# Feed-forward of a four-stage kernel: repeated-column constants, a later x rounding, and the residual added on VectorE

### What is the reference?

```
def fp4_quant_dequant(x):                      # blocks of 16 along the last dim
    xb = x.reshape(..., n // 16, 16)
    scale = maximum(max(abs(xb), -1) / 6.0, 1e-12)
    xn = xb / scale
    idx = searchsorted(MID, abs(xn))           # nearest of 0, .5, 1, 1.5, 2, 3, 4, 6
    return GRID[idx] * sign(xn) * scale

fp4_linear(x, w) = fp4_quant_dequant(x) @ fp4_quant_dequant(w).T

h   = silu(fp4_linear(x, w_gate)) * fp4_linear(x, w_up)      # 352 wide
out = layernorm(x + fp4_linear(h, w_down))
```

### What was edited?

Three things. The two constants of `fp4_scales` (1e-12 and a factor just below 1) become one column each, read with step zero along the row, in place of full rows. In VectorE's order, x's steps 2 to 4 are spread over the second and third product, and steps 5 and 6, on which GpSimd's `x_round` waits, stand behind `h_scale`. The identity matmul that put x into `ps_d` is gone; VectorE adds x to `ps_d` into a new buffer `res`, from which the statistics and the normalization read, and TensorE's next `down` waits for that add in place of the normalization.

```diff
 def fp4_scales(nc, dve, done, base, q, blocks, x, limits, i=0, steps=range(7)):
         if step == 1:
-            v.scalar_tensor_tensor(scale[:], amax[:], 1.0 / 6.0, limits[:, 0, 0:blocks], ALU.mult, ALU.max).then_inc(done, 1)
+            v.scalar_tensor_tensor(scale[:], amax[:], 1.0 / 6.0, limits[:, 0:1].to_broadcast([P, blocks]), ALU.mult, ALU.max).then_inc(done, 1)
...
         if step == 3:
-            v.tensor_tensor(inv[:], inv[:], limits[:, 1, 0:blocks], ALU.mult).then_inc(done, 1)
+            v.tensor_tensor(inv[:], inv[:], limits[:, 1:2].to_broadcast([P, blocks]), ALU.mult).then_inc(done, 1)
...
-        limits = sb("limits", [P, 2, HB_])
+        limits = sb("limits", [P, 2])
+        res = sb("res_f", [P, QT, D])
...
-                        nc.scalar.activation(y[:, par, t], ps_d[:, t * D:(t + 1) * D], ACT.Identity, scale=rstd[:, 1, t:t + 1],
+                        nc.scalar.activation(y[:, par, t], res[:, t], ACT.Identity, scale=rstd[:, 1, t:t + 1],
...
                 def statistics(r):
                     dve.wait_ge(down_ps, r + 1)
+                    after(dve, y_ok, r * QT)
+                    nc.vector.tensor_tensor(res[:], ps_d[:].rearrange("p (t d) -> p t d", d=D),
+                                            x_all[:, r * QT:(r + 1) * QT, :], ALU.add).then_inc(f_chain, 1)
+                    dve.wait_ge(f_chain, 2 * r + 1)
                     for t in range(QT):
-                        last = nc.vector.bn_stats(stats[:, t], ps_d[:, t * D:(t + 1) * D])
+                        last = nc.vector.bn_stats(stats[:, t], res[:, t])
                     last.then_inc(f_chain, 1)
-                    dve.wait_ge(f_chain, r + 1)
+                    dve.wait_ge(f_chain, 2 * r + 2)
...
                         for t in range(QT):
                             product(r, t)
                             if exists(r + 2):
-                                x_measure(r + 2, (range(0, 2), range(2, 5), range(5, 7), ())[t])
+                                x_measure(r + 2, (range(0, 2), range(2, 4), range(4, 5), ())[t])
                         h_measure(r, par, range(0, 1))
                     if exists(r - 1):
                         h_scale(r - 1, 1 - par)
+                    if exists(r + 2) and exists(r):
+                        x_measure(r + 2, range(5, 7))
                     if exists(r - 2):
                         statistics(r - 2)
...
                 def down(r):
-                    after(pe, y_ok, r * QT)
-                    nc.tensor.matmul(ps_d[:], ident[:], x_all[:, r * QT:(r + 1) * QT, :].rearrange("p t d -> p (t d)"), start=True, stop=False)
                     pe.wait_ge(hT_ok, 3 * (r + 1))
+                    after(pe, f_chain, 2 * (r - 1) + 1)
                     for t in range(QT):
                         for c, (a, n) in enumerate(FC3):
                             last = nc.tensor.matmul(ps_d[:, t * D:(t + 1) * D], h_hatT[0:n, c, t * P:(t + 1) * P], downT[0:n, c],
-                                                    start=False, stop=(t == QT - 1 and c == 2))
+                                                    start=(c == 0), stop=(c == 2))
```

More of the change, by code:

```diff
@@ L1692, in _ @@
                 make_identity(nc, ident, ident_ok)
-                nc.gpsimd.memset(limits[:, 0], 1e-12).then_inc(limits_ok, 1)
-                nc.gpsimd.memset(limits[:, 1], HALF_ULP_DOWN).then_inc(limits_ok, 1)
+                nc.gpsimd.memset(limits[:, 0:1], 1e-12).then_inc(limits_ok, 1)
+                nc.gpsimd.memset(limits[:, 1:2], HALF_ULP_DOWN).then_inc(limits_ok, 1)
                 nc.gpsimd.memset(w_raw[:], 0.0).then_inc(w_zeroed, 1)
```

### What does the profiler show before the change?

How to read it: one execution, slowest core, us unless ns; L and a number is a source line. 1 busy time by engine, 2 the same in 40 slices (tenths; PEclk the granted TensorE clock), 3 DMA queues, 4 the chain that set the end, 5 groups by cost and what they waited for, 6 DMA issues and landing times. The chain is left out here.

```text
span 2732.2 us, 63453 instructions
## 1 busy us (share of the span) xinstructions
PE 2211.0 (81%) x22909; PEld 1512.9 (55%) x22909; DVE 2042.6 (75%) x4695; ACT 1833.1 (67%) x5049; POOL 1586.0 (58%) x1218
## 2 busy tenths in 40 slices
PE   6999999999999998299326788788788788547776
PEld 4666666666666666299314555555555555325554
DVE  5777777777777773256736788888888888779995
ACT  5888888888888884056218888888888888512232
POOL 3444334444443341455525788888878878847775
PEclk9999999999999997599758899899899899857878
DMA  3000000000000004033228888888878888500000
GB/s 88 15 15 14 14 14 16 14 16 15 14 14 14 15 11 145 31 96 96 77 76 169 168 160 159 169 159 162 163 154 166 164 159 161 103 8 12 16 15 21
DMA packets 308708, 211.63 MB, mean 77 GB/s; under 512 B 89506, under 2 KB 303043, under 8 KB 308419
## 3 DMA queue, kind: packets, MB, share of 16 engines
q1 hardware_dynamic: 304322, 199.45, 35.3%
q0 software_dynamic: 4096, 8.40, 1.1%
HBM read 171.58 MB, written 36.18 MB: 76 GB/s over the span
## 5 line engine op out<-in xcount | busy, mean ns | idle before, releaser
L1203 POOL TENSOR_TENSOR hs<-hs,c_rep 128x1024 f32<-128x1024 f32 x256 | 602.1, 2361 | 144.5 <-DVE hs L1396 144.5
L1396 DVE TENSOR_TENSOR_SCAN hs<-decay,ps_bx 128x1024 f32<-128x1024 f32 x256 | 582.1, 2277 | 94.8 <-ACT decay L1324 48.7
L284 ACT ACTIVATE probs<-neg_s,neg_max 128x256 f32<-128x256 f32 x1024 | 511.9, 503 | 62.7 <-DVE neg_max L366 62.3
L366 DVE CUSTOM_DVE_ANT_0 neg_s<-clipped,ps_rel 128x256 f32<-128x256 f32 x1024 | 369.0, 416 | 172.6 <-DVE clipped L355 143.8
L1324 ACT ACTIVATE decay<-rep,a_sb 128x255 f32<-128x255 f32 x1024 | 431.0, 497 | 37.6 <-DMA rep<-d_dram 35.3
L292 ACT COPY probsT<-ps_T 128x512 f32<-128x512 f32 x512 | 295.0, 576 | 144.0 <-PE ps_T L490 144.0
L355 DVE TENSOR_SCALAR clipped<-ps_qk 128x1024 f32<-128x1024 f32 x256 | 312.2, 1220 | 70.5 <-PE ps_qk L466 65.4
L1516 PE MATMUL ps_bx<-ident_s,w_bx 128*128 128x128 f32 x2048 | 287.1, 284 | 56.8 <-DVE hs L1396 45.9
L1516 PEld LDWEIGHTS ps_bx<-ident_s,w_bx 128*128 128x128 f32 x2048 | 226.6, 144 | 171.4 <-issue 82.5
L466 PE MATMUL ps_qk<-kT,q_blk 64*128 64x256 f32 x2048 | 292.0, 404 | 3.3 <-POOL q_blk L193 1.8
L1462 PE MATMUL ps_as<-xT_s,w_conv 128*128 128x256 f32 x512 | 179.5, 513 | 131.7 <-ACT xT_s L1266 131.7
(11 more groups left out here) (247 smaller groups left out, 3951.5 us busy)
## 6 DMA issues: line engine op xcount, KB each, us to landing
rep<-d_dram SPq DMA_DIRECT2D x512, 256.0 KB, 7.6
q_c<-q_dram SPq DMA_DIRECT2D x512, 8.0 KB
d_dram<-delta SPq DMA_DIRECT2D x32, 256.0 KB, 3.9
rows_by_expert<-zero_rows SPq DMA_DIRECT2D x20, 256.0 KB, 3.9
rows<-rows_by_expert SPq DMA_DIRECT2D x20, 256.0 KB, 3.0
outputs_by_expert<-y_st SPq DMA_DIRECT2D x20, 256.0 KB
w_all<-in_moe_packed_w SPq DMA_DIRECT2D x1, 4624.0 KB, 14.4
x_st<-in_attn_x SPq DMA_DIRECT2D x32, 128.0 KB, 2.1
```

The costliest lines, as they stand in the source:

```text
L284: last = nc.scalar.activation(probs[:, u % 2, n], neg_s[:, u % 2, n], ACT.Exp, scale=-1.0, bias=neg_max[:, u % 2, n:n + 1], accum_out=row_ ...
L366: last = nc.vector.tensor_tensor_reduce(out=neg_s[:, u % 2, n], in0=clipped[:, u % 4, hh, c], in1=ps_rel[:, c, hh], scale=-1.0, scalar=3.0 ...
L1203: nc.gpsimd.tensor_tensor(hs[:, g % HB], hs[:, g % HB], c_rep[:, q % 3].unsqueeze(1).to_broadcast([P, CT, L]), ALU.mult).then_inc(prod_ok, 1)
L1396: nc.vector.tensor_tensor_scan(hs[:, g % HB].rearrange("p j t -> p (j t)"), decay[:, g % 4].rearrange("p j t -> p (j t)"), ps_bx[:, g % 2] ...
```

### How long did it take before?

| | |
|---|---|
| time, median of 3 runs | 2737.38 us (2732.67 to 2737.52) |
| profiled execution | 2733.9 us, span 2732.2 us |
| feed-forward in the span | about 2425 to 2732 us |
| busy from 2500 to 2550 us | VectorE 48.5, GpSimd 37.4, TensorE 34.7, ScalarE 14.2 us |
| granted TensorE clock there | 0.80 |

### Faster or slower?

The edit hardly moved the run time (+0.50%).

The kernel after takes 2747.85 us (median of 6 runs, 2746.14 to 2749.80) against 2734.74 us before (6 runs): ratio 1.0050, 95% interval 1.0037 to 1.0063. It is 13 us slower. The profiled execution took 2746.14 us with a span of 2744.4 us. The granted TensorE clock over the whole execution is 0.891, and 0.892 before. From 2437 to 2706 us it is 0.77, and 0.79 before, but there VectorE sits idle for TensorE for 0.8 us in all, and 6.7 us before, so this clock does not explain the longer rounds.

The account below looks back on a forecast made before the run. VectorE, with hardly any idle time, sets the sixteen rounds of about 18.5 us. Per round -0.55 + 0.65 + 1.0 = +1.1 us, over 16 rounds +17, rounded down to +15 for overlap: 2752 us, range 2703 to 2766.

Parts of the forecast that it names:

- a repeated column would not free the two x steps: VectorE's two-input 128x32 steps, 2.17 and 2.52 us: their roughly 4 us of waiting per round for GpSimd probably stays.
- one reading path: VectorE's two x steps wait for GpSimd's h rounding passes as if both needed one reading path; roughly 4 us per round.
- scaling h would win 0.55 us: h_hat on VectorE, 2.17 us beside GpSimd's x rounding against 1.62 us for its shape; moving x's rounding behind saves 0.55 us.
- x's three GpSimd passes would then hold up two small h steps by 0.5 us each: GpSimd's x passes, about 1.26 us each, beside VectorE's two small h steps: these wait some 0.5 us each.
- the residual add on VectorE costs 0.65 us: VectorE's new add costs about 0.65 us, by 412 ns for half the columns; TensorE's identity product goes but does not limit.
- the next h rounding on GpSimd would be pushed back: On GpSimd, x's moved passes push back the inverse deviation and with it the next h rounding; no size given.
- the costs simply add over 16 rounds: Feed-forward rounds: -0.55 + 0.65 + 1.0 = +1.1 us each, 16 rounds +17 us, rounded down to +15 for overlap.
- The chance of 0.40 for a faster kernel: Whole kernel: faster by over 0.2% given 0.40, within 0.2% 0.12, slower 0.48.
- 2703 us as the low end: Whole kernel: lower end of the forecast range of 2703 to 2766 us.

### Why was the prediction right?

It forecast 2752 us, and the kernel takes 2747.85 us, 13 us or 0.50% slower than before (interval 0.37 to 0.63%). The main cause: VectorE sets the round (busy 259.8 of the 269 us from 2437 to 2706 us, 253.5 before), and the change lengthens it from 18.55 to 19.45 us, by a residual add of 0.72 us and by 0.86 us of new waiting for GpSimd in two small steps of h's quantization (its scale and its factor just below 1), against 0.56 us won at the scaling of h and 0.12 us at all other steps. The repeated column, the one part that could have paid for this, wins nothing: with full rows the round is 19.45 us too.

- **That a repeated column would not free the two x steps: right, and shown.** The prediction took them to wait for GpSimd's rounding passes as if both needed one reading path, step zero or not. That image was the author's and no run shows such a path; the runs show how long the steps last and when they end. After the change the steps still last 2.23 and 2.51 us (medians) and end with the GpSimd pass beside them. With full rows put back in place of the columns the medians move by 2 ns at most and the round stays at 19.45 us. With both steps replaced by a reciprocal, which has one input and leaves out the floor and the factors, they take 0.35 us inside a GpSimd pass, the round falls to 16.76 us and the kernel to 2710.98 us. So in these runs the wait of these steps goes with their second input in SBUF, full row or single column. A reciprocal is another operation as well; but a product of two tensors, which is the operation of the factor step, took 0.46 us inside the same pass with one of its inputs in PSUM, so a product did not wait there for being a product.
- Having one input in SBUF did not by itself spare an operation the wait. In the first round of the kernel after, VectorE's exponent step of h (`qh_magic<-qh_xn`, a tensor_scalar with one input, in SBUF) took 1.63 us beside GpSimd's third x pass, against 0.89 us in the middle rounds.
- **That scaling h would win 0.55 us once x's rounding moves behind it: right.** It went from 2.17 to 1.62 us.
- **That x's three GpSimd passes would then hold up two small h steps by 0.5 us each: right in kind, the split was wrong.** The scale step grew by 0.74 us and the factor step by 0.12 us, 0.86 us instead of 1.0. Each ended 0.10 us after the pass that was under way when it started, so the position within a pass decided: begun 0.41 us into a pass the scale step took 0.96 us, begun 0.22 us before the end of one (with the residual back on TensorE) 0.32 us. An even split had no ground. The length of a pass was also not what its source gives: 3.17 us for 1408 columns is 1.15 us for 512 in proportion, not 1.26; the passes took 1.27, 1.27 and 1.06 us.
- **That the residual add on VectorE costs 0.65 us and TensorE's saved product gives nothing back: nearly right.** The add takes 0.68 us, 0.72 us until the next operation starts. With x's rounding put back in its old place and the add kept, the rounds were 19.25 us, +0.70, and the kernel took 2742.78 us.
- **That the next h rounding on GpSimd would be pushed back: hardly.** GpSimd starts it 0.17 us after VectorE's first product of the round, against 0.11 us in a round of the kernel before in which VectorE did not wait for that product. The inverse deviation itself did move back, from 3.46 to 6.20 us after the start of h's scaling.
- **That the costs simply add over 16 rounds: this is the step that was too simple.** The sum was 1.1 us a round, 0.65 of it the add and 0.45 the new order, and +15 us in all; measured are 0.90 us in the middle rounds and 12.4 us from the first to the last round. The parts do not add: in a middle round the add alone costs 0.70 us, the new order alone 0.80 us, both together 0.90 us (from first to last 9.8, 9.7 and 12.4 us). With the residual put back on TensorE the kernel still took 2747.02 us, because most of the 0.72 us saved came back as waiting: VectorE's steps came earlier against GpSimd's passes, and the multiplication of h, begun with the third x pass, took 2.48 us instead of 1.65. The add fills time that the new order would have spent waiting for GpSimd anyway. The forecast missed this overlap in its reasons, and that it came close is in part luck: the 1.0 us for the small steps was not worked out from where they start within a pass, and happened to lie near the 0.86 us that they cost with the add in place. Of the 4 us between forecast and measurement 2.6 are the base: it started from 2737.38 us, the median of the first three runs of the kernel before, and the median of six is 2734.74 us.
- **The chance of 0.40 for a faster kernel, and 2703 us as the low end: the column did not free the two x steps; had it done so, such a time was near.** The column left them at 2.23 and 2.51 us. With both waits truly gone, by the reciprocals, the kernel took 2710.98 us. What remained of the wait then was 0.97 us of idle time in front of the scaling of h, and 0.09 us at x's own multiplication (0.77 against 0.68 us).

### What carries over to other kernels?

When a tiny VectorE operation takes microseconds and ends exactly with a GpSimd operation, count its inputs in SBUF: making the second one a repeated column changed nothing here (2.23 and 2.51 us with the row and with the column), while an operation without it (0.35 us) and one that read it from PSUM (0.46 us) ran inside the same pass. Then look in the trace whether the operation put in its place waits too; a tensor_scalar with one input did (1.63 against 0.89 us). Moving GpSimd work out from under one VectorE operation put it under others (`h_hat` went from 2.17 to 1.62 us, the h scale step from 0.22 to 0.96 us), so list which two-input operations will stand beside it, and at what point of it they start. On the engine that sets the round, the addition hid here in a wait that another part of the same change made (9.8 and 9.7 us alone, 12.4 us together), so price the parts together and not one by one.

### What was not expected of the hardware?

The wait went both ways. In two cases where a VectorE operation with two SBUF inputs was in progress when GpSimd's turn came, GpSimd's instruction was drawn out: its step on four elements takes 0.21 us in the kernel after, but 1.58 us beside the multiplication of h when the residual is back on TensorE, and its second h pass takes 3.49 us behind x's multiplication in place of 3.16 us once the two x steps are reciprocals.

A second input in SBUF was not the only thing that brought a wait. In the kernel after, two tensor_scalar steps of h, each with one input in SBUF, take part in one, the first as the side that waits, the second as the side that is waited for (timeline of the kernel after):

```profile
2433.24 2.32 POOL L1712 TENSOR_TENSOR x_hat<-qx_xn,qx_scale 128x512 f32<-128x512 f32 x1
2434.68 1.63 DVE L1613 TENSOR_SCALAR qh_magic<-qh_xn 128x1408 int32<-128x1408 int32 x1
...
2551.41 0.89 DVE L1613 TENSOR_SCALAR qh_magic<-qh_xn 128x1408 int32<-128x1408 int32 x1
...
2552.34 0.90 DVE L1615 TENSOR_SCALAR qh_magic<-qh_magic 128x1408 f32<-128x1408 f32 x1
2552.42 0.87 POOL L1731 TENSOR_TENSOR rstd_f<-rstd_f 128x4 f32<-128x4 f32 x1
```

The first took 1.63 us where GpSimd's third x pass ran until 0.88 us after its start, and 0.89 us in a middle round. Beside the second, GpSimd's multiplication of four elements took 0.87 us and ended 0.05 us after it; in the last two rounds, with nothing on VectorE, it takes 0.20 us. No run here changed these steps, so why they wait and a reciprocal does not stays open.

Freeing the two waiting x steps by reciprocals was worth 2.69 us a round (19.45 to 16.76 us) though they gave up about 4.0 us between them (2.23 + 2.51 - 2 x 0.35): VectorE then stood idle 0.97 us in front of `h_hat` in those rounds, waiting for GpSimd's second h pass.
